# Row transforms with 64 moving columns in place of 128, in a fused convolution, spectral, box and wavelet kernel

**Profiler page.** The page is one execution under the profiler, slowest core; times in us unless marked ns, Lnnn a source line. Parts: engine busy times, 40 slices in busy tenths (PEclk is TensorE's granted clock), DMA queues, the critical chain, the costliest instruction groups (busy, mean ns, idle before and its releaser), DMA issues. The chain is left out here.

```text
span 1171.6 us, 28650 instructions
## 1 busy us (share of the span) xinstructions
PE 1053.2 (90%) x11604; PEld 954.6 (81%) x11604; DVE 948.2 (81%) x2189; ACT 623.1 (53%) x1263; POOL 319.4 (27%) x213
## 2 busy tenths in 40 slices
PE   0699989999999989999989799999998999899675
PEld 0699989999999989999977688777777777777553
DVE  8478857877688847985768688899999999999985
ACT  5323353325423353212545477767777777777665
POOL 0344013430344013440122344432332332233000
PEclk9999999999999989999999799999999999899999
DMA  9565078614774078600001500002443444441244
GB/s 388 213 235 184 1 294 336 224 48 201 299 256 146 13 295 323 229 0 1 1 1 62 227 2 1 1 1 80 134 132 124 144 145 145 145 145 73 109 179 180
DMA packets 27454, 167.43 MB, mean 143 GB/s; under 512 B 3168, under 2 KB 3296, under 8 KB 11872
## 3 DMA queue, kind: packets, MB, share of 16 engines
q1 hardware_dynamic: 23904, 141.04, 33.2%
q10 hardware_dynamic: 3456, 25.17, 5.2%
HBM read 107.47 MB, written 58.72 MB: 142 GB/s over the span
## 5 line engine op out<-in xcount | busy, mean ns | idle before, releaser
L387 PE MATMUL ps<-Whi,conv_mem 128*128 128x128 f16 x2048 | 345.2, 220 | 8.0 <-POOL conv_mem L816 8.0
L388 PE MATMUL ps<-Wlo,conv_mem 128*128 128x128 f16 x2048 | 345.2, 220 | 0.0
L389 PE MATMUL ps<-Whi,conv_mem 128*128 128x128 f16 x2048 | 345.1, 220 | 0.0
L836 POOL TENSOR_TENSOR conv_mem<-x,conv_mem 128x512 f16<-128x512 f32 x128 | 148.6, 1161 | 311.6 <-ACT conv_mem L732 311.6
L387 PEld LDWEIGHTS ps<-Whi,conv_mem 128*128 128x128 f16 x2048 | 201.2, 98 | 8.6 <-POOL conv_mem L816 5.7
L388 PEld LDWEIGHTS ps<-Wlo,conv_mem 128*128 128x128 f16 x2048 | 201.2, 98 | 0.0
L389 PEld LDWEIGHTS ps<-Whi,conv_mem 128*128 128x128 f16 x2048 | 201.2, 98 | 0.0
L816 POOL TENSOR_TENSOR conv_mem<-conv_mem 128x1161 f16<-128x1161 f32 x32 | 74.3, 2322 | 252.8 <-ACT conv_mem L645 252.8
L533 PE MATMUL ps<-cst,work 128*128 128x256 f32 x512 | 137.8, 393 | 0.0
L545 PE MATMUL ps<-boxm,conv_mem 128*128 128x256 f16 x1024 | 133.2, 273 | 0.0
L952 DVE SCALAR_TENSOR_TENSOR x<-ps,small,x 128x1024 f32<-128x1024 f32 x64 | 82.2, 1284 | 57.1 <-PE ps L389 56.8
(11 more groups left out here) (215 smaller groups left out, 1925.2 us busy)
## 6 DMA issues: line engine op xcount, KB each, us to landing
x<-x_pairs SPq DMA_DIRECT2D x32, 1024.0 KB, 6.5
out<-x SPq DMA_DIRECT2D x32, 1024.0 KB, 5.2
x_dram<-x ACTq DMA_DIRECT2D x24, 1024.0 KB, 7.0
x<-x_dram SPq DMA_DIRECT2D x24, 1024.0 KB, 6.5
conv_mem<-x_blocks SPq DMA_DIRECT2D x32, 580.5 KB, 3.8
work<-x_blocks SPq DMA_DIRECT2D x32, 580.5 KB, 3.8
x<-coeff SPq DMA_DIRECT2D x8, 1024.0 KB, 6.1
cst<-const SPq DMA_DIRECT2D x1, 1290.0 KB, 21.9
```

The costliest lines, as they stand in the source:

```text
L387: mm(o, xh, Whi[:, d, :], start=d == 0, stop=False)
L388: mm(o, xh, Wlo[:, d, :], start=False, stop=False)
L389: last = mm(o, xl, Whi[:, d, :], start=False, stop=d == 3)
L836: gp.tensor_tensor(xlo[n % 4].rearrange("p r w -> p (r w)"), X[1 - n // C % 2][:, n % C, :, :].rearrange("p r w -> p (r w)"), xhi[n % 4].r ...
```

**Timings so far.**

| what | value |
|---|---|
| time, median of 3 runs | 1171.81 us (1171.61 to 1172.1) |
| profiled execution | 1173.42 us, its span 1171.6 us |
| TensorE busy | 1053.2 us (90% of the span) |
| weight loads busy | 954.6 us (81%) |
| VectorE busy | 948.2 us (81%) |
| ScalarE busy | 623.1 us (53%) |
| mean granted TensorE clock | 0.979 |
| line 415, all four images | 1024 records of products, busy 119.7 us, 277 ns each; 1024 loads, busy 116.2 us, 192 ns each |

**Task.**

```python
x = x + conv3x3(_gn(x), weight, bias)
x = x + spectral(_gn(x))     # rfftn, the lowest 32 x 32 modes mixed over channels, irfftn
x = x + box17x17(_gn(x))
x = x + wavelet_pyramid(_gn(x), 3)

# the spectral layer, where the change acts
Wc = einsum('or,rijc->oijc', proj, coeff_real) + 1j * einsum('or,rijc->oijc', proj, coeff_imag)
x_ft = fft.rfftn(x, axes=(-2, -1))
out_modes = einsum('bcij,oijc->boij', x_ft[:, :, :32, :32], Wc)
```

**Modification.** The table `fh` is stored without its zeros, 64 columns per row parity. Each row transform moves 64 columns and writes 64 columns, so four channels lie side by side in the first 256 columns of a bank, and ScalarE's copy reads those. The constants shrink by 128 columns. The number of products, their stationary operands and their order stay the same.

```diff
-for _name, _n in (("fh", 2 * 128), ("dw", 2 * 2 * 128), ...
+for _name, _n in (("fh", 4 * M), ("dw", 2 * 2 * 128), ...
...
     fh = np.stack([np.cos(th), -np.sin(th)], 2).reshape(K, 2, 2 * M)
-    put("fh", np.pad(fh, ((0, 0), (0, 0), (0, 128 - 2 * M))))
+    put("fh", fh)
...
                     for cc in range(4):
                         for r in range(2):
-                            last = mm(ps[:, 4 + n % 3, 128 * cc:128 * cc + 128], X[h][:, 4 * c4 + cc, r, 128 * wh:128 * wh + 128],
+                            last = mm(ps[:, 4 + n % 3, 2 * M * cc:2 * M * cc + 2 * M], X[h][:, 4 * c4 + cc, r, 128 * wh:128 * wh + 128],
                                       fh[:, r, :], start=r == 0, stop=r == 1)
                     last.then_inc(S["rows_done"], 1)
...
                     act.wait_ge(S["rows_done"], b * 16 + n + 1)
                     act.activation(A[:, wh, :, 4 * c4:4 * c4 + 4].rearrange("p s c -> p c s"),
-                                   ps[:, 4 + n % 3, :].rearrange("p (c s) -> p c s", c=4)[:, :, 0:2 * M], ACT.Copy).then_inc(S["a_ready"], 1)
+                                   ps[:, 4 + n % 3, 0:8 * M].rearrange("p (c s) -> p c s", c=4), ACT.Copy).then_inc(S["a_ready"], 1)
```

More of the change, by code:

```diff
@@ L37 @@
 _at = 0
-for _name, _n in (("fh", 2 * 128), ("dw", 2 * 2 * 128), ("e", 2 * H), ("g", 2 * W), ("d1v", 2 * 128), ("d2v", 2 * 128),
+for _name, _n in (("fh", 4 * M), ("dw", 2 * 2 * 128), ("e", 2 * H), ("g", 2 * W), ("d1v", 2 * 128), ("d2v", 2 * 128),
                   ("d3v", 2 * 128), ("edge", 1), ("first", 1), ("lower", 1), ("column", 1), ("gsel", 16), ("ident", 128), ("avg", 128), ("var", 128), ("one", 128)):
```

**Outcome.** The edit cost 4.4% of the run time.

The kernel became slower: 1222.19 us (1220.84 to 1225.97) against 1171.71 us in the same series, a ratio of 1.0436 with a 95% interval of 1.0411 to 1.046. The forecast was 1171.5 us and no change.

A forecast was written before the change was run, and what follows sets the result against it. TensorE was taken to bound the row transforms, paced by 1024 weight loads at 0.112 us that the diff leaves in place; 1024 x 0 = 0, so 1171.5 us, no change, range 1165 to 1176.

The forecast's parts named there:

- That the weight loads pace these products, and not the columns: Row transforms, line 415: 1024 weight loads, 0.112 us from start to start, set TensorE's pace; 64 columns go no faster.
- That nothing else moves, so the sum is 0: Whole kernel: 1024 x 0 = 0, less perhaps 0.05 us where each of four stages ends on a shorter product.
- the pace of 0.112 us: Row transforms, first image: start to start of weight loads, (7.22 - 0.19) / 63, expected unchanged with 64 columns.
- The clock as the strongest way to slower: Row transforms: if half-empty products counted as idleness, the clock would halve, about 1286 us; slower by over 0.2%: 0.12.
- Its price of 115 us: Clock halved throughout the row transforms: four stages of 256 x 0.112 = 28.7 us taking twice as long.
- products of 1 and 16 columns: Statistics products, lines 368 and 359: loads at 0.11 us each despite fewer columns, taken as evidence that loads set the pace.
- the idle time of 0.0 in the rows of line 415: Row transforms of the first image: TensorE's own records show no idle time, so TensorE was taken to set the pace.

**Why the prediction was wrong.**

The main cause: with 64 moving columns TensorE's granted clock fell from 1.00 to 0.50 in the middle of the row transforms of three images out of four, after TensorE had stopped for about 0.6 us to wait for the statistics, and the weight loads then followed each other every 0.213 us in place of 0.112. The three stages grew by 15.5, 15.4 and 18.3 us, 49.2 us of the 49.6 us by which the span grew. The columns are to blame and not the layout: with the old layout and 64 columns the kernel took 1224.68 us, with the new layout and 128 columns 1171.47 us.

- **That the weight loads pace these products, and not the columns,** held as far as the runs go. At full clock 64 loads with 64 moving columns fill 7.22 us, as they did with 128. So the change had nothing to give: also where the clock held throughout, with 128 columns in the five groups around the stop and 64 in the other 11 of 16, the kernel took 1171.86 us, no less than before. The columns are ruled out by this; that it is the loads is the likeliest reading, but no run changed the stationary operand. The Trainium skill, page "TensorE: Matmul & The Clock Gate", section "LDWEIGHTS (loading the stationary operand)", has the length of a load depend on the columns of the stationary operand; by its figure an estimate is 128 / 1.2 = 107 ns. At full clock the loads followed each other every 112 ns, near that, while each record was 192 ns long; at half clock it was every 213 ns, and there the measurement decides.
- **That nothing else moves, so the sum is 0** is the step that failed. It took the pace of 0.112 us as fixed and left the clock out of the sum, while that pace holds at full clock only. In its place the runs showed that the clock fell to 0.50 in three images, which cost 49.2 us. The columns that looked like waste were what kept the clock up over the stop: with 128 columns the same stop of 0.58 us left it at 1.00.
- **The clock as the strongest way to slower,** at a chance of 12%, named the right quantity under the wrong condition, that half-empty products count as idleness by themselves. Its price of 115 us (all four stages at half speed from start to end) was too high. Narrow products alone did not lower the clock: with the statistics products that TensorE waited for moved one group later, so that it did not stop, 64 columns ran at 1.00 in all four stages, and the kernel took 1168.49 us. It took narrow products and the stop together; with 128 columns in the five groups around the stop and 64 in the rest the clock held as well. So the loss began behind the stop, in the middle of the stage, and came in three images out of four of the profiled execution.
- **The evidence that misled:** products of 1 and 16 columns were read for their pace alone. They were two or four records between long runs of wide products, and could say nothing of what a whole stage of narrow ones does to the clock. And the idle time of 0.0 in the rows of line 415 was read as TensorE having none. It did stop in that very stretch, the row transforms of the first image, but the trace puts the wait to line 363:

```profile
141.60 0.30 PEld L363 LDWEIGHTS ps<-st,cst 128*128 128x128 f32 x2 [0.59 <-DVE st L870]
```

The Trainium skill, page "TensorE: Matmul & The Clock Gate", section "Part 1: The HAM clock gate", has the array's clock passed in full or in part by how busy the engine has been of late. The trace agrees that there are two levels, 1.00 and 0.50. Busy time by the records did not tell which of them was granted: in the slow stretch products were in flight for 26.00 us of 26.00.

Not settled: why one image of four escapes with narrow products and the stop. It was the first image in the profiled execution of the changed kernel and the second in that of the old layout with 64 columns, each with a stop of 0.57 us, so it is not tied to the image. Nor is it settled where 0.8 us of the 3.8 us come from that the kernel with 64 columns and without the stop gains; its shorter stages account for 3.0.

**What to carry to other kernels.**

Before columns of zeros are taken out of products, read whether the columns pace them at all: here they did not, and half the columns saved nothing. Then look for short stops of TensorE in the same stretch: here narrow products and a wait of 0.6 us together lost the full clock, where either alone did not, and the remedy that gained (1168.49 us) was to issue the small dependent product one group later, so that TensorE did not wait. When a stage grows for no reason in the program's order, read the granted clock by window before anything else.

**What the runs showed of the hardware.**

Between narrow products a stop of 0.58 to 0.67 us was enough to lose the full clock in three images out of four, and narrow products did not win it back: TensorE stayed at 0.50 for the rest of each of these stages, 30 us and more. In the last image of the changed kernel the clock rose again only after the column transforms, with 128 columns, had begun at 604.08 us, as these windows of it show:

```profile
600.00:604.00 4.00, 3.91 (x18) 3.70 (x18) 0.06 (x1) 1.17 (x2) 0.00 (x0) 0.50 0.00 0
604.00:608.00 4.00, 3.92 (x18) 3.92 (x19) 1.65 (x12) 0.50 (x3) 0.00 (x0) 0.50 0.00 0
608.00:612.00 4.00, 4.00 (x35) 4.00 (x34) 1.40 (x4) 1.49 (x5) 0.00 (x0) 0.93 0.00 0
```

TensorE counts as busy for 3.9 us of 4 in the first two of them and for 4.00 in the third, so the busy share hardly tells them apart; the granted clock does.
